# Down projection: four buffers for each half of the weights, with loads issued four row blocks ahead

## The diff under test

The two halves of the down weights get four buffers of 512 columns each in place of two, with a semaphore for each; the buffers of the input rows move up by 2,048 columns to make room. SyncE issues the first four loads of each half ahead of a pass, and then one load of each half for every block done, four blocks ahead, with the first four of the next pass behind the last ones of this pass. In the loop of the first half, the load of two of the next pass's input row blocks stands after block 8 in place of block 12.

```diff
--- before.py
+++ after.py
@@ -116,9 +116,9 @@
         wo_bf = SCR[:, 0:8192]
         wg_sl = [SCR[:, 8192 + i * 1024:8192 + (i + 1) * 1024] for i in range(2)]
         wu_sl = [SCR[:, 10240 + i * 1024:10240 + (i + 1) * 1024] for i in range(2)]
-        wdA_sl = [SCR[:, 12288 + i * 512:12288 + (i + 1) * 512] for i in range(2)]
-        wdB_sl = [SCR[:, 13312 + i * 512:13312 + (i + 1) * 512] for i in range(2)]
-        xp6 = [SCR[:, 14336 + i * 2048:14336 + (i + 1) * 2048].bitcast(F32) for i in range(6)]
+        wdA_sl = [SCR[:, 12288 + i * 512:12288 + (i + 1) * 512] for i in range(4)]
+        wdB_sl = [SCR[:, 14336 + i * 512:14336 + (i + 1) * 512] for i in range(4)]
+        xp6 = [SCR[:, 16384 + i * 2048:16384 + (i + 1) * 2048].bitcast(F32) for i in range(6)]
         hpr = xnT[:, 0:12288]
         s_t = xnT[:, 12288:16384]
         prod = xnT[:, 16384:20480]
@@ -153,8 +153,8 @@
         d_wo = sem("d_wo")
         d_wg = [sem(f"d_wg{i}") for i in range(2)]
         d_wu = [sem(f"d_wu{i}") for i in range(2)]
-        d_wdA = [sem(f"d_wdA{i}") for i in range(2)]
-        d_wdB = [sem(f"d_wdB{i}") for i in range(2)]
+        d_wdA = [sem(f"d_wdA{i}") for i in range(4)]
+        d_wdB = [sem(f"d_wdB{i}") for i in range(4)]
         d_xp = [sem(f"d_xp{i}") for i in range(6)]
         d_out = [sem(f"d_out{i}") for i in range(6)]
 
@@ -355,20 +355,20 @@
 
             def down_a(it, hc):
                 te.wait_ge(v_hp, it * NHC + hc + 1)
-                te.wait_ge(d_wdA[hc % 2], 16 * (it * NHC // 2 + hc // 2 + 1))
+                te.wait_ge(d_wdA[hc % 4], 16 * (it * NHC // 4 + hc // 4 + 1))
                 if hc == 0 and it:
                     te.wait_ge(v_ot, it * 4)
                 for oc in range(4):
-                    t = mm(dn_ap[oc], wdA_sl[hc % 2][:, oc * 128:(oc + 1) * 128],
+                    t = mm(dn_ap[oc], wdA_sl[hc % 4][:, oc * 128:(oc + 1) * 128],
                            hpr[:, hc * 512:(hc + 1) * 512], hc == 0, hc == NHC - 1)
                 t.then_inc(p_dA, 1)
 
             def down_b(it, hc):
-                te.wait_ge(d_wdB[hc % 2], 16 * (it * NHC // 2 + hc // 2 + 1))
+                te.wait_ge(d_wdB[hc % 4], 16 * (it * NHC // 4 + hc // 4 + 1))
                 for oc in range(4):
                     if hc == 0:
                         te.wait_ge(a_g2, it * 8 + oc + 1)
-                    t = mm(dn_ap[oc], wdB_sl[hc % 2][:, oc * 128:(oc + 1) * 128],
+                    t = mm(dn_ap[oc], wdB_sl[hc % 4][:, oc * 128:(oc + 1) * 128],
                            hpr[:, hc * 512:(hc + 1) * 512], hc == 0, hc == NHC - 1)
                 t.then_inc(p_dB, 1)
 
@@ -670,10 +670,10 @@
             sy.wait_ge(d_cv, 16 * 3 * NHC)
 
             def load_wdA(it, hc):
-                sy.dma_start(out=wdA_sl[hc % 2], in_=wsc[2, hc][:, 0:512]).then_inc(d_wdA[hc % 2], 16)
+                sy.dma_start(out=wdA_sl[hc % 4], in_=wsc[2, hc][:, 0:512]).then_inc(d_wdA[hc % 4], 16)
 
             def load_wdB(it, hc):
-                sy.dma_start(out=wdB_sl[hc % 2], in_=wsc[2, hc][:, 512:1024]).then_inc(d_wdB[hc % 2], 16)
+                sy.dma_start(out=wdB_sl[hc % 4], in_=wsc[2, hc][:, 512:1024]).then_inc(d_wdB[hc % 4], 16)
 
             def load_x(rts):
                 for rt in rts:
@@ -681,26 +681,26 @@
                         sy.wait_ge(d_out[rt % 6], 16 * (rt // 6))
                     sy.dma_start(out=xp6[rt % 6], in_=xin[rt * 128:(rt + 1) * 128, :]).then_inc(d_xp[rt % 6], 16)
 
-            load_wdA(0, 0)
-            load_wdA(0, 1)
-            load_wdB(0, 0)
-            load_wdB(0, 1)
+            for hc in range(4):
+                load_wdA(0, hc)
             load_x(range(4))
+            for hc in range(4):
+                load_wdB(0, hc)
             for it in range(nIT):
-                for hc in range(1, NHC):
-                    if hc + 1 < NHC:
-                        sy.wait_ge(p_dA, it * NHC + hc)
-                        load_wdA(it, hc + 1)
-                    if hc == 12 and it + 1 < nIT:
+                for hc in range(NHC):
+                    sy.wait_ge(p_dA, it * NHC + hc + 1)
+                    if hc + 4 < NHC:
+                        load_wdA(it, hc + 4)
+                    elif it + 1 < nIT:
+                        load_wdA(it + 1, hc + 4 - NHC)
+                    if hc == 8 and it + 1 < nIT:
                         load_x(range(it * 4 + 4, it * 4 + 6))
                 for hc in range(NHC):
                     sy.wait_ge(p_dB, it * NHC + hc + 1)
-                    if hc + 2 < NHC:
-                        load_wdB(it, hc + 2)
-                    if hc < 2 and it + 1 < nIT:
-                        load_wdA(it + 1, hc)
-                    if hc >= NHC - 2 and it + 1 < nIT:
-                        load_wdB(it + 1, hc - NHC + 2)
+                    if hc + 4 < NHC:
+                        load_wdB(it, hc + 4)
+                    elif it + 1 < nIT:
+                        load_wdB(it + 1, hc + 4 - NHC)
                 for rp in range(4):
                     rt = it * 4 + rp
                     sy.wait_ge(v_ot, rt + 1)
```

## The computation

```python
def reference(x, Wq, bq, Wk, bk, Wv, bv, Wo, bo, w_gate, w_up, w_down):
    xn = _layernorm(x, axis=-1)
    s = _L0_attn_ref(xn, Wq, bq, Wk, bk, Wv, bv, Wo, bo)
    g = _silu(_L0_ffn_ref(xn, w_gate, w_up, w_down))
    return x + s * g

def _L0_ffn_ref(x, w_gate, w_up, w_down):      # weights are int32, scaled by 1/127
    gate = jnp.einsum('bsd,hd->bsh', x, wg)
    up = jnp.einsum('bsd,hd->bsh', x, wu)
    h = jax.nn.silu(gate) * up
    return jnp.einsum('bsh,dh->bsd', h, wd)
```

## The kernel as it stood

| what | value |
|---|---|
| time, median of 3 runs | 4068.89 us (4064.05 to 4142.55) |
| profiled execution: time, and span of its slowest core (core 3) | 4058.68 us, 4057.1 us |
| spans of the 8 cores | 4025.6 to 4057.1 us |
| PE, ACT, DVE busy, share of the span | 70%, 35%, 17% |
| mean granted TensorE clock, core 3 | 0.888 |
| chain that ended last: PE, ACT, DMA, issue, DVE, SyncE's queue | 47%, 24%, 11%, 9%, 6%, 3% |
| of it, loads from the weight scratch, and loads of input rows | 5%, 2% |
| loads from the scratch by SyncE | 384 of 128 KB, median 2.5 us from issue to landing |
| loads from the scratch by ScalarE, by GpSimd | 192 of 256 KB each, 2.6 and 3.1 us |
| loads of input rows by SyncE, MLP stage | 32 of 512 KB, 4.7 us |

### Profiler output for the unedited kernel

One profiled execution on the slowest core, in us unless ns is written; L12 is line 12 of the kernel. 1 busy time (PEld: TensorE's weight loads), 2 busy tenths in 40 slices (PEclk: granted clock), 3 DMA queues, 4 the chain that ended last, 5 costly groups with the idle time before them and its releaser, 6 DMA issues.

```text
span 4057.1 us, 42365 instructions; the slowest of 8 cores (4025.6 to 4057.1 us)
## 1 busy us (share of the span) xinstructions
PE 2827.0 (70%) x15056; PEld 1107.3 (27%) x15056; DVE 672.7 (17%) x1472; ACT 1433.2 (35%) x1411; POOL 186.0 (5%) x310
## 2 busy tenths in 40 slices
PE   1177656686656686656776675777887979787887
PEld 1142121241211231211321221333332434333333
DVE  3421030120120210210210300111111111111111
ACT  2216616536436346356266265111111111111111
POOL 0000010000010000000100000000000101000000
PEclk9998878888878888888888787898989999999999
DMA  4240040030040020020300000544343434343443
GB/s 120 78 50 1 1 55 1 6 45 1 8 47 1 19 32 1 19 37 1 54 20 1 21 1 22 112 118 128 104 144 105 146 108 142 108 138 113 127 124 112
DMA packets 208950, 250.33 MB, mean 62 GB/s; under 512 B 101584, under 2 KB 150736, under 8 KB 208112
## 3 DMA queue, kind: packets, MB, share of 16 engines
q0 software_dynamic: 99696, 79.79, 11.5%
q1 hardware_dynamic: 81408, 117.49, 9.3%
q10 hardware_dynamic: 27648, 50.34, 4.3%
HBM read 241.25 MB, written 35.65 MB: 68 GB/s over the span
## 4 chain that ended last, share of the span: by engine, by line
PE 47%; ACT 24%; DMA 11%; issue 9%; DVE 6%; SPq 3%; ACTq 0%; DVEq 0%; POOL 0%; POOLq 0%
PE S L213 35%; ACT SCR L456 15%; PE C L213 6%; ACT SCR L461 5%; DMA SCR<-wsc 5%; PE DEN L213 4%; DMA SCR<-SCR 3%; SPq L667 3%; DMA SCR<-x 2%; DVE SCR L568 1%; ACT xnT L500 1%; DVE SCR L600 1%; DVE SCR L580 1%; DVE SCR L578 1%; ACT ctxT L427 1%
## 5 line engine op out<-in xcount | busy, mean ns | idle before, releaser
L213 PE MATMUL S<-xnT,SCR 128*128 128x512 bf16 x5248 | 1288.4, 397 | 275.9 <-DVE SCR L568 137.8
L213 PEld LDWEIGHTS S<-xnT,SCR 128*128 128x128 bf16 x5248 | 516.4, 101 | 1005.5 <-issue 496.1
L213 PE MATMUL S<-SCR 64*128 64x512 bf16 (+3 forms) x2304 | 416.8, 409 | 522.0 <-ACT SCR L456 337.3
L456 ACT ACTIVATE SCR<-S 128x3072 bf16<-128x3072 f32 x224 | 611.8, 2731 | 240.6 <-PE S L213 240.3
L461 ACT ACTIVATE SCR<-S 128x1536 bf16<-128x1536 f32 (+3 forms) x320 | 372.1, 1192 | 453.4 <-PE S L213 448.7
L213 PE MATMUL C<-SCR 128*64 128x512 bf16 (+3 forms) x2304 | 444.3, 434 | 66.5 <-DVE SCR L600 66.2
L522 ACT ACTIVATE xnT<-S 128x512 bf16<-128x512 f32 x192 | 114.6, 597 | 724.0 <-PE S L213 724.0
L213 PEld LDWEIGHTS S<-SCR 64*128 64x128 bf16 x2304 | 127.6, 99 | 834.2 <-issue 789.6
L213 PE MATMUL DEN<-SCR 128*32 128x512 bf16 (+3 forms) x2320 | 317.7, 434 | 0.0
L600 DVE TENSOR_TENSOR SCR<-SCR,tri_s 128x128 bf16<-128x128 bf16 x512 | 81.1, 220 | 1336.5 <-ACT SCR L461 1336.3
L639 DVE TENSOR_TENSOR xnT<-xnT,S 128x512 bf16<-128x512 bf16 x192 | 132.1, 688 | 691.3 <-PE S L213 691.3
(11 more groups left out here) (71 smaller groups left out, 1246.9 us busy)
## 6 DMA issues: line engine op xcount, KB each, us to landing
SCR<-wsc SPq DMA_DIRECT2D x384, 128.0 KB, 2.5
SCR<-wsc ACTq DMA_DIRECT2D x192, 256.0 KB, 2.6
SCR<-wsc POOLq DMA_DIRECT2D x192, 256.0 KB, 3.1
ctxT<-x SPq DMA_DIRECT2D x32, 512.0 KB, 3.5
SCR<-SCR SPq DMA_DIRECT2D x256, 64.0 KB, 2.0
SCR<-x SPq DMA_DIRECT2D x32, 512.0 KB, 4.7
out<-SCR SPq DMA_DIRECT2D x32, 512.0 KB, 2.9
wsc<-wg_l POOLq DMA_DIRECT2D x24, 256.0 KB, 15.0
```

Source lines behind the costliest of these rows:

```text
L213: return te.matmul(out, w, x, start=start, stop=stop, skip_group_check=True, **kw)
L456: sc.activation(P[:, 0:3072], S6, AF.Exp, scale=0.125).then_inc(a_e, 1)
```

## On the chip

Run time went down by 5.0%.

The changed kernel takes 3861.44 us (median; 3856.89 to 3867.16) against 4064.05 us (4059.47 to 4068.89): a ratio of 0.9502, with a 95% interval of 0.9481 to 0.9523, or about 203 us less. The program has a second, slower state in some of its executions, and every time from here on is from executions in the fast one.

A forecast was written before the change was run, and what follows sets the result against it. The prediction took TensorE to set the MLP's pace, stopped by down weight loads and late input rows. Gains of 109 + 42 = 151 us, all on TensorE's chain, gave 3918 us, range 3880 to 3985.

The forecast's parts named there:

- the reason given for four buffers: Down weight loads: each gets three further blocks, 3 x 0.87 = 2.6 us, against a 2.5 us median landing, so waits nearly go.
- The term of the second half: Second half of the down projection: of 124.2 us of scratch waits, 15 us stay for late landings, about 109 us gained.
- The term of the input row loads: Middle transposes of a pass: two input rows loaded earlier remove seven waits of 5.98 us, 42 us.
- The way to a slower end: MLP: denser matmuls lower the clock to 0.79, costing about 250 us, ending near 4170 us; slower by over 2%: chance 0.02.
- the wait of about 10 us that the change was said to leave in place: End of a pass: TensorE's other waits on ScalarE, behind an output store and a load, stay; no gain counted.

## Looking back

### Why the prediction was right and where it was wrong

**The cause was right.** The prediction held that TensorE sets the pace of the MLP and stops there for loads of the down weights and for input rows that are loaded late; both were so. The kernel was faster mainly because each load of the second half's down weights got more time to land. With two buffers a load could start only when the block two before it was done, and only one block's matmuls, 0.87 us, ran in that time; two blocks took 3.40 us, so 2.53 us passed from the end of a block to the start of the next one in its buffer. With four, three blocks cover that time. Four buffers for that half alone, with the input row loads left late and the first half left at two buffers, gave a ratio of 0.9665, and the second half of the down projection fell from 325.3 to 191.2 us over the eight passes. Three buffers gave 231.4 us. With the whole change it is 189.9 us; these 135.4 us are two thirds of the 204.2 us that the MLP stage lost. The earlier input row loads give the other third, 62.9 us when they alone were moved.

**That the reason given for four buffers held was partly luck.** The prediction set the 2.6 us of three blocks against a median landing of 2.5 us. That median mixes the first half's loads, 3.0 us, with the second half's, 2.1 us. The time to cover is the 2.53 us of the rows, of which 2.1 us are the landing; the rest lies between a block's end and the issue, and between the landing and the next matmul. That the two figures come out alike is chance.

**The forecast of 3918 us was 57 us too high, because both terms of its sum were too small.** It forecast 151 us less; the measured medians give 203 us. The two terms fell short by 50 us. Both were mis-sized in the same way: they counted idle time that the trace labels as waits, and took it for the whole cost of a stop.

**The term of the second half was put at 109 us; it is 135.4.** It kept 15 us of the 124.2 us for late landings, and over eight passes 9.5 us stayed; and the labelled wait of 124.2 us is core 3's, 126.8 on the mean of the cores. The larger part is time that no label shows. Of the 135.4 us, the labelled idle time inside the second half, from 15.85 to 1.19 us a pass, is 117.3; 18.1 us were not labelled. The rows show where such time hides. In the kernel before, a block's last matmul starts at 3461.31 us and is drawn 0.38 us long, to 3461.69:

```profile
3461.31 0.38 PE L213 MATMUL C<-xnT,SCR 128*128 128x512 bf16 x1
```

The next one starts at 3463.26, and the trace calls 1.57 us idle. Where nothing waits, the next matmul starts 0.22 us after the one before and not 0.38, so this stop cost 1.73 us. Each stop hides about 0.16 us in the drawn end of the matmul ahead, and a stop shorter than that shows no idle time at all. Taken from start to start over all cores, 14.0 of the 18.1 us stood in front of labelled stops (102 of them before and 18 after, 0.16 us each), and 4.1 us in stops too short for a label. The Trainium skill, "Perfetto Trace Analysis", section "Summary: the profiler window per engine type", says that TensorE's end in a trace is an estimate; these rows agree.

**The term of the input row loads was put at 42 us; it is 65.3.** It took seven waits of 5.98 us for all that the late load cost. That wait was the shortest of the seven on its core; the mean over all cores is 6.40 us, 44.8 us in all. The stop from the last matmul ahead of the middle transposes to the first behind them was 9.81 us and became 2.48, so 7.33 us went, which is 0.93 more than the labelled 6.40: each of the two groups of transposes took 1.01 us and now takes 0.61. And the 19 matmuls behind the stop took 6.26 us and now take 4.26. With four buffers and the loads put back late these two were 9.93 and 6.11 us, with two buffers and the loads moved early 2.48 and 4.26: it is the late load that makes the matmuls behind it slow. Why it was late, the rows of the kernel before show, here around the same stop:

```profile
3391.24 0.85 SPq L682 DMA_DIRECT2D SCR<-x  x2
3395.24 1.24 ACT L500 ACTIVATE xnT<-SCR,lnbi,lnsc 128x1024 bf16<-128x1024 f32 x1 [6.33 <-DMA SCR<-x]
```

TensorE's last matmul ahead of the stop ended at 3390.76 us, and only then did SyncE issue the two loads: on the mean of all 56 middle stops (7 passes, 8 cores) 0.48 us behind that end. So TensorE waited for the whole landing and for ScalarE's 1.24 us behind it. In the changed kernel the loads are issued 12.5 us before that end.

The granted clock shows why the matmuls behind the stop were slow. The busy times of the kernel before, just behind a middle stop and a little later (columns: us; busy time of PE, PEld, which is TensorE's weight loads, DVE, ACT and POOL; clock, DMA share, GB/s):

```profile
3400.00:3406.00 6.00, 6.00 (x22) 2.40 (x20) 0.82 (x2) 0.60 (x1) 0.00 (x0) 0.65 0.11 29
3407.00:3413.00 6.00, 6.00 (x30) 2.70 (x28) 0.69 (x1) 0.77 (x2) 0.54 (x1) 1.00 0.58 159
```

and of the changed kernel just behind its middle transposes:

```profile
3292.60:3298.60 6.00, 6.00 (x32) 2.79 (x30) 1.38 (x2) 0.60 (x1) 0.54 (x1) 1.00 0.27 64
```

TensorE had idled 5.98 us, and in the 6 us behind it the mean granted clock was 0.65, between the level of 1.2 GHz (0.5) and that of 2.4 GHz (1.0). Without that wait, with only 1.59 us of idle time left between the two groups of transposes, it is 1.00 there. The Trainium skill, "TensorE: Matmul & The Clock Gate", section "What's actually happening", describes a clock that falls when the array idles and comes back with activity; these rows agree. The stops of 1 to 2 us in the second half did not lower the clock: it was 1.00 there before the change too.

**The way to a slower end did not come.** It held that denser matmuls would bring the clock down to 0.79 through the MLP, at a price of about 250 us; 1,150 us of matmuls at 0.79 in place of 0.99 would be some 290 us longer (1,150 x 0.99 / 0.79, less 1,150), so the price was put too low as well. With the second half run dense, the clock in it was 1.00 and in the gate and up loop behind it 1.00. The low clock at the end of a pass, 0.79 before and 0.78 after, stands where TensorE waits for ScalarE and the input rows, the wait of about 10 us that the change was said to leave in place and did.

**The range was too narrow.** With every labelled wait of the two places gone it would have been 4069 - 124.2 - 7 x 5.98 = 3903 us; the low end, 3880 us, left 23 us for costs that carry no label, and these came to more: 18 us in the second half, and about 21 us around the middle stops (65.3 less 44.8). Two readings of the rows were off without a part in this: the waits on ScalarE over all eight passes were 138.3 us and not 130.1, since the rows began after the first pass's middle, and the row loads moved by three blocks and not by four.

### What to carry to other kernels

The number of buffers follows from one stop, read in the loop itself: the period of a round (here 3.40 us for two blocks with two buffers: one block's matmuls, and the 2.53 us until the next block in the same buffer could start) divided by the time of one block (0.87 us), rounded up. That gave four, and three were measurably short. A median landing from a table that mixes several loops is no substitute. Four blocks take 3.48 us, little more than the round, and 1.2 us of labelled waits a pass stayed; whether a fifth buffer would take them away was not run. Give the buffers only to the loop that is short against the landing: the first half of the same weights, with 16 other matmuls in each block, gained nothing from them. When a stop of TensorE is priced from a trace, take the time from start to start against the undisturbed pitch, and for a stop of several microseconds add what the matmuls behind it lose by the clock; the labelled idle time was 117 of 135 us in one place and 45 of 65 us in the other.

### What the runs showed of the hardware that was not expected

A labelled wait of 6.4 us on TensorE (mean) cost 9.3 us: 7.33 us up to the next gate matmul, with transposes at 1.01 in place of 0.61 us in it, and 2.0 us over the 19 matmuls behind. Loads of 128 KB, one for every 0.86 us, went through one queue, with the core's DMA at 161 GB/s and all eight cores running the same program, while the median landing of one rose only from 2.1 to 2.2 us (lines L676 of the two kernels). Two loads of 512 KB issued in the same queue ahead of a weight load of the first half, where a block takes 4.3 us, made TensorE wait no longer for the weights: with two buffers and the row loads moved early the scratch wait was 123.5 us, against 124.2.
